# Layer 2's weight preparation moved from a block of its own into layer 1's turns

**Profiler page.** How to read it: one execution, slowest core, us unless ns; L and a number is a source line. 1 busy time by engine, 2 the same in 40 slices (tenths; PEclk the granted TensorE clock), 3 DMA queues, 4 the chain that set the end, 5 groups by cost and what they waited for, 6 DMA issues and landing times. The chain is left out here.

```text
span 2084.2 us, 44541 instructions
## 1 busy us (share of the span) xinstructions
PE 1630.6 (78%) x12728; PEld 1167.2 (56%) x12729; DVE 1161.1 (56%) x3735; ACT 896.5 (43%) x2117; POOL 562.5 (27%) x825
## 2 busy tenths in 40 slices
PE   1788888868999579989957788885655858888887
PEld 0555665633444357779945566564553646666565
DVE  3677777645565244434427677773441127677674
ACT  0466665643444323435525565552001214445444
POOL 1011111021333335522222323231651013333321
PEclk9899999989999879999978999997557879999999
DMA  6322332229900000012234434440002223434432
GB/s 221 77 63 66 71 76 61 62 82 290 291 4 1 1 15 29 31 42 62 62 105 95 90 89 92 94 84 3 28 8 80 78 73 90 98 76 93 97 76 47
DMA packets 213894, 161.74 MB, mean 78 GB/s; under 512 B 21981, under 2 KB 196927, under 8 KB 213414
## 3 DMA queue, kind: packets, MB, share of 16 engines
q1 hardware_dynamic: 197936, 134.16, 26.1%
q0 software_dynamic: 10496, 19.31, 3.9%
q10 hardware_dynamic: 5366, 7.09, 1.0%
HBM read 69.11 MB, written 92.80 MB: 78 GB/s over the span
## 5 line engine op out<-in xcount | busy, mean ns | idle before, releaser
L426 ACT ACTIVATE prob<-T 128x384 f32<-128x384 f32 (+1 forms) x768 | 363.1, 525 | 169.0 <-PE T L276 129.6
L541 DVE TENSOR_REDUCE rowmax<-S 128x1 f32<-128x256 f32 x512 | 210.8, 412 | 0.0
L540 DVE TENSOR_REDUCE rowmax<-S 128x1 f32<-128x128 f32 x512 | 144.3, 282 | 110.8 <-PE S L254 108.3
L543 DVE TENSOR_REDUCE rowmax<-S 128x2 f32<-128x512 f32 x256 | 164.2, 683 | 52.1 <-PE S L258 52.1
L235 PE MATMUL S<-tri,ident_b 128*128 128x256 bf16 x512 | 145.7, 285 | 52.9 <-DMA stack<-parts_dram 49.7
L235 PE MATMUL T<-tri,ident_b 128*128 128x256 bf16 x512 | 145.1, 283 | 53.6 <-DMA stack<-shift 42.6
L298 PE MATMUL O<-prob,vaug 128*32 128x256 f32 (+1 forms) x3072 | 185.9, 361 | 1.4 <-ACT prob L426 1.4
L414 ACT ACTIVATE oTn<-O 128x256 f32<-128x256 f32 x192 | 73.6, 383 | 195.1 <-PE O L298 193.3
L632 POOL TENSOR_TENSOR X<-X,gated 128x256 f32 (+1 forms) x48 | 34.9, 727 | 412.9 <-DVE gated L577 410.5
L254 PE MATMUL S<-stack 65*128 65x256 bf16 x512 | 143.9, 281 | 0.0
L274 PE MATMUL T<-stack 128*128 128x256 bf16 x512 | 143.6, 280 | 0.0
(11 more groups left out here) (400 smaller groups left out, 4100.6 us busy)
## 6 DMA issues: line engine op xcount, KB each, us to landing
stack<-parts_dram SPq DMA_DIRECT2D x192, 192.0 KB, 4.3
parts_dram<-parts SPq DMA_DIRECT2D x96, 192.0 KB, 2.3
sparse_x<-zeros SPq DMA_DIRECT2D x1, 16896.0 KB, 61.8
sparse_y<-zeros SPq DMA_DIRECT2D x1, 16896.0 KB, 121.1
parts_dram<-parts SPq DMA_DIRECT2D x96, 128.0 KB, 1.9
parts_dram<-parts SPq DMA_DIRECT2D x96, 64.0 KB, 1.7
prob<-sparse_x SPq DMA_DIRECT2D x72, 64.0 KB, 1.8
sparse_y<-prob POOLq DMA_DIRECT2D x72, 64.0 KB, 1.8
```

The lines of the kernel that those rows point to most:

```text
L426: act.activation(m.prob[:, h % PRING, 0:W], m.T[h % 2][:, 0:W], ACT.Exp, scale=scale)\
L540: dve.tensor_reduce(m.rowmax[:, 0, h:h + 1], S[:, 0:128], AX.X, ALU.max)
L541: r = dve.tensor_reduce(m.rowmax[:, 1, h:h + 1], S[:, 128:384], AX.X, ALU.max)
L543: r = dve.tensor_reduce(m.rowmax[:, :, h:h + 1], S[:, :].rearrange("p (k c) -> p k c", k=TT), AX.X, ALU.max)
```

**Timings so far.**

| what | us |
|---|---|
| median of 3 runs | 2079.02 (2078.63 to 2095.19) |
| profiled execution, its own time | 2085.84 |
| its span | 2084.2 |
| TensorE busy in the span | 1630.6 (78%) |
| VectorE busy | 1161.1 (56%) |
| ScalarE busy | 896.5 (43%) |
| GpSimd busy | 562.5 (27%) |
| layer 1, first statistics to last addition to X | 453.06 to 727.46 |
| first block, ScalarE's queue, first issue | 2.99 |
| the clearing operations of the old block (L2472 to L2478) | 739.13 to 741.76 |
| VectorE's wait for the router's logits in layer 2's first turn | 2.20 |
| a GpSimd operation on 128x1024 floats in layer 1 (L1516) | 1.04 |
| stalls of ScalarE's queue in the first block (two issues) | 5.38 and 4.89 |

**Computes.**

```python
# attention of layer 2: products of factors alone, independent of x
k_eff = (W_dq.T @ W_uq.T @ W_uk).reshape(nh, hs, kvl)
v_eff = (W_uv.T @ W_o.T).reshape(kvl, nh, hs).transpose(1, 0, 2)
c_kv = x @ W_dkv.T
q = (x @ W_dq.T @ W_uq.T).reshape(B, T, nh, hs).transpose(0, 2, 1, 3)
...
# experts of layer 2: the gain g multiplies the rows of W1
xn = _rmsnorm(x, g)
h = jnp.einsum('btc,ech->bteh', xn, W1) + b1
```

**Modification.** The six factor loads join the later loads of the first block, into a scratch tile that layer 1 uses only from turn 2 on. A class `LatentWeights` holds the products: TensorE issues them ahead of its turns in layer 1, VectorE does three moves ahead of its turns and three at the end of turn -2. GpSimd scales two of the ten experts at the end of each of the turns 0 to 4. The clearing of counts and gate buffers is done by VectorE in the first turn of `route_layer`, between the normalization and the routing, and ScalarE's first write to a gate buffer waits for it. The block `layer2_weights` is gone.

```diff
@@ route_layer
+        rows_dve = Steps(sem("rows_dve"), "clear0 clear1 ones0 ones1")
...
+                            act.wait_ge(rows_dve.sem, rows_dve.at(0, "ones1"))
...
+            def clear():
+                dve.memset(w.counts[:, :, :].rearrange("p k e -> p (k e)"), 0.0)
+                for gT in w.gT:
+                    dve.memset(gT, 0.0).then_inc(rows_dve.sem, 1)
+                dve.tensor_tensor(w.b2x[32:33, :], w.b2s[32:33, 0, :], w.b2s[32:33, 1, :], ALU.add)
+                dve.wait_ge(rows_dve.sem, rows_dve.at(0, "clear1"))
+                for gT in w.gT:
+                    dve.memset(gT[32:33, :], 1.0).then_inc(rows_dve.sem, 1)
...
+                    if cur is None:
+                        clear()
                     route(nxt, q, t)
@@ recurrent_layer
+        latent.open(sem)
...
+            latent.tensor(pe)
             pair_turns(body)
...
+                if t.t == -2:
+                    latent.last_moves(dve)
+            latent.first_moves(dve)
             pair_turns(body)
...
+                latent.gpsimd(pool, t.t)
             pair_turns(body)
@@ layer2
-    w.dq = m.prob[0:32, 4, 0:128]
...
-    load(w.dq[:, :], "L2_attn_W_dq", stage="layer2")
...
+    w.scratch = sb("scratch", [P, 1440 + 2 * SPARSE_TILES])
+    w.dq, w.uqT, w.dkv, w.keffT, w.veff = (w.scratch[0:32, P * i:P * i + P] for i in range(5))
+    w.uk, w.uv = (w.scratch[:, 640 + 32 * i:672 + 32 * i] for i in range(2))
+    w.oT, w.qT = (w.scratch[:, 704 + P * i:832 + P * i] for i in range(2))
+    load(w.dq, "L2_attn_W_dq")
...
+    load(w.oT, "L2_attn_W_oT")
@@
-def layer2_weights(nc, ctx, m, w, factors):
...
+class LatentWeights:
+    def __init__(self, m, w):
+        self.m, self.w = m, w
+    def open(self, sem):
+        self.pe = Steps(sem("latent_pe"), "q qT v k value rows")
+        self.dve = Steps(sem("latent_dve"), "q qT v k value rows")
+    def tensor(self, pe):
+        m, w = self.m, self.w
+        pe.matmul(m.S[0][:, 0:P], w.dq, w.uqT, start=True, stop=True).then_inc(self.pe.sem, 1)
+        pe.matmul(m.S[1][:, 0:P], w.uqT, w.dq, start=True, stop=True).then_inc(self.pe.sem, 1)
+        pe.matmul(m.T[0][0:32, 0:P], w.uv, w.oT, start=True, stop=True).then_inc(self.pe.sem, 1)
+        pe.wait_ge(self.dve.sem, self.dve.at(0, "v"))
+        pe.matmul(m.T[1][0:32, 0:P], w.uk, w.qT, start=True, stop=True).then_inc(self.pe.sem, 1)
+        pe.matmul(m.F[0][:, 0:P], w.dkv, w.veff, start=True, stop=True).then_inc(self.pe.sem, 1)
+        pe.wait_ge(self.dve.sem, self.dve.at(0, "k"))
+        pe.matmul(m.F[1][:, 0:P], w.dkv, w.keffT, start=True, stop=True).then_inc(self.pe.sem, 1)
+        pe.wait_ge(self.dve.sem, self.dve.at(0, "rows"))
+    def move(self, dve, name, dst, src, by=1.0):
+        dve.wait_ge(self.pe.sem, self.pe.at(0, name))
+        dve.tensor_scalar(dst, src, by, None, ALU.mult).then_inc(self.dve.sem, 1)
+    def first_moves(self, dve):
...
+        self.move(dve, "q", w.w["A"], m.S[0][:, 0:P])
+        self.move(dve, "qT", w.qT, m.S[1][:, 0:P])
+        self.move(dve, "v", w.veff, m.T[0][0:32, 0:P])
+    def last_moves(self, dve):
...
+        self.move(dve, "k", w.keffT.rearrange("p (d h) -> p h d", h=HEADS),
+                  m.T[1][0:32, 0:P].rearrange("p (h d) -> p h d", h=HEADS))
+        self.move(dve, "value", w.w["V"], m.F[0][:, 0:P], 0.5)
+        self.move(dve, "rows", w.w["B"], m.F[1][:, 0:P])
+    def gpsimd(self, pool, turn):
+        w = self.w
+        if 0 <= turn < 5:
+            experts = w.W1[:, 2 * turn:2 * turn + 2, :]
+            pool.tensor_scalar(experts, experts, w.g[:, 0:1] if turn == 0 else w.g[:, 1:2], None, ALU.mult)
@@ build
-        layer2_weights(nc, ctx, m, w2, loads["layer2"])
```

More of the change, by code:

```diff
@@ L871, in place @@
                    .then_inc(Q.sem, 1)
-            def tiles(b):
-                return m.X[:, bass.ds(G * b, G), :]
+            def clear():
[6 more added lines that the diff above has]
+                    dve.memset(gT[32:33, :], 1.0).then_inc(rows_dve.sem, 1)
             def body(t):
@@ L1122, in _, with recurrent_layer @@
                 pool.wait_ge(stored[r].sem, stored[r].at(SPARSE_TILES // RING - 1, "y"))
-def recurrent_layer(nc, m, w, store=None, prefetch=()):
+def recurrent_layer(nc, m, w, latent, store=None, prefetch=()):
     ctx = ExitStack()
@@ L2331, in sparse_buffers @@
     w.number, w.number_row = m.lists[:, at:at + SPARSE_TILES], m.lists[:, at + SPARSE_TILES:at + 2 * SPARSE_TILES]
-    w.scratch = hold = sb("scratch", [P, 1440 + 2 * SPARSE_TILES])
+    hold = w.scratch
     w.over = hold[:, 0:K * B * TT].rearrange("p (e j) -> p e j", e=K)
@@ L2410, in layer2 @@
     load(w.g[:, 1:2], "L2_ffn_g_routed", col=True)
-    w.dq = m.prob[0:32, 4, 0:128]
[L2413 to L2417, removed]
-    load(w.dq[:, :], "L2_attn_W_dq", stage="layer2")
[L2419 to L2426, removed]
+    w.scratch = sb("scratch", [P, 1440 + 2 * SPARSE_TILES])
[3 more added lines that the diff above has]
+    load(w.dq, "L2_attn_W_dq")
+    load(w.uqT, "L2_attn_W_uqT")
+    load(w.dkv, "L2_attn_W_dkv")
+    load(w.uk, "L2_attn_W_uk")
+    load(w.uv, "L2_attn_W_uv")
+    load(w.oT, "L2_attn_W_oT")
     w.w = {k: sb(k, [P, P]) for k in "ABV"}
@@ L2484, in build @@
         m = Memory(nc, ctx)
-        loads = {"first": [], "later": [], "layer2": []}
+        loads = {"first": [], "later": []}
         def load(dst, name, col=False, row=False, every=False, chunks=None, stage="first"):
@@ L2609, in build @@
         if 1 in layers:
-            recurrent_layer(nc, m, w1, store=args["out"] if layers[-1] == 1 else None,
+            recurrent_layer(nc, m, w1, LatentWeights(m, w2), store=args["out"] if layers[-1] == 1 else None,
                             prefetch=(clear_sparse, free_used))
-        layer2_weights(nc, ctx, m, w2, loads["layer2"])
         if 2 in layers:
```

**Predicted.** No engine's throughput was taken as the bound, but three seams where everything waits for one short chain. Terms: 2.8 + 3.6 + 0.4 + 0.3 - 14.2 = -7.1 us, so 2072.0 us, range 2068.0 to 2077.0.

**Outcome.** Faster: a run takes 0.67% less time than it did.

| | us |
|---|---|
| before, median of 12 runs | 2081.07 (2078.63 to 2095.19) |
| after, median of 12 runs | 2068.09 (2063.39 to 2075.1) |
| ratio | 0.9933 (95% interval 0.9913 to 0.9952) |
| profiled execution after, its own time and its span | 2066.06, 2064.4 |

The kernel became faster by 0.7%: 13.9 us by the ratio (10 to 18 us by its interval), where 7.1 us were forecast.

What follows compares the result with a forecast made beforehand.

Steps and rivals of the forecast that it cites:

- The main cause of the gain: Between layers 1 and 2: of 15.0 us, a block boundary of about 0.8 us stays, some 14.2 us go.
- Six more issues in ScalarE's queue: End of the first block: six issues at 0.46 to 0.49 us each put layer 0 back by about 2.8 us.
- Products ahead of layer 1's turns: Head of layer 1: products and moves delay first statistics and first transposes, estimated to add 3.6 us.
- Clearing in layer 2's first turn: Layer 2's first turn: 2.6 us of VectorE, 2.2 us of it within its wait for the logits; about 0.4 us added.
- Scaling on GpSimd: Ends of layer 1's turns: five scalings, about 1.04 us each, off the path within GpSimd's waits; 0.3 us allowed.
- The step that failed: Layers with unchanged code: the forecast's sum holds no term for them.
- The rival by which it would have become slower: First block and layer 1: longer queue stalls, 5 us, and scalings holding up turns, 5 us; 2082 us, given little chance.
- the one by which the loads cost nothing in the stalls: First block's queue: loads issued within the stalls cost nothing, giving 2069 us; no chance stated.

**Why the prediction was right in its sign and too small.**

The main cause of the gain is the one that the prediction named: a block of its own between layers 1 and 2 prepared layer 2's weights while nothing else ran. From layer 1's last addition to layer 2's first statistics 15.0 us stood on the path: 4.4 us of factor loads, 4.4 of products and moves, 3.1 of scaling, 2.6 of clearing, and its ends. After the change 0.75 us are left, 14.25 gone; the prediction said 14.2. Partial undoings bear it out: with the loads and products back in the old block the gap was 9.57 us and the kernel 0.33% faster than before, with the scaling alone put back between the layers 4.06 us and 0.24% faster, against 0.67% for the whole change.

What comes back elsewhere was sized well too, but for the time of one operation:
- Six more issues in ScalarE's queue, which ends the first block: forecast 2.8 us, measured 2.04 in the pair of traces and 2.25 over ten traces. The rate of one issue was right; the queue's two stalls, 5.47 and 4.89 us, fell on two of the new loads and were as long as before (5.38 and 4.89). The kernel before with six idle loads added, and the scratch tile moved for them, was slower by 0.27% (0.09% to 0.45%).
- Products ahead of layer 1's turns: forecast 3.6 us, measured 3.41. The first three moves hold VectorE's statistics back, and the last one TensorE's first transposes.
- Clearing in layer 2's first turn: forecast 0.4 us, measured 0.34.
- Scaling on GpSimd: one operation was forecast at 1.04 us, from another operation on as many elements, and took 2.86. The size was wrong by nearly three times, and the conclusion held only because GpSimd's waits had the room: behind a scaling it still waited 5.5 us for its next input (8.35 before). Layer 1 from its first transposes to its end took 270.8 us, as before (270.6), and 270.9 with the scaling taken out of it again; other traces, with the scaling in it or not, have up to 272.6.

These terms sum to -8.46 us in the pair of traces, 1.4 us beyond the forecast of -7.1.

The step that failed is one that the prediction put at nothing without a reason: that the layers whose code the change leaves alone keep their time. The kernel gained 13.9 us by the ratio (10 to 18), 5.5 us more than the places where the change acts account for. Nine kernels, with their traces, split this rest. It is not the tiles' place in SBUF (moving the scratch tile alone: ratio 1.0006), not the later start of layer 0 (six idle loads more: layer 0 took 406.9 us, against 406.8 without them), and not the block's absence (with loads and products still in the old block the short wait of layer 3, below, was there). It goes with the engine that scales the experts. In four variants of the kernel in which VectorE does it, the total lies 0.5 us above the sum of the places changed on average; in five measurements of four kernels in which GpSimd does it, 5.7 us below. Each single value has an interval of 3 to 5 us to either side, and the nearest two are both -2.5, so it is the averages that tell the groups apart. Putting only the scaling back on VectorE cost 8 to 9 us, of which the gap accounts for 3.3.

One part of this is seen directly, in the first turn of layer 3's attention. There SyncE issues the stores of a tile (`parts`) to DRAM and waits for them before it issues the loads (`stack`) that TensorE's score matmuls need. That wait was 2.1 to 2.5 us in all five traces with the scaling on VectorE and 1.2 to 1.3 us in all five with it on GpSimd, and TensorE's first score matmul came 20.3 and 18.7 us behind the stage's start on average: 1.6 us. The DMA queue q14, which the profile calls an instruction queue, shows what differs. With the long wait two of its packets, of 8 KB each, start 13.3 to 14.0 us behind the start of the stage, and the last packets of the store come behind both, up to 14.5 to 15.0 us. With the short wait one of the two starts at 1.9 to 2.2 us instead, while the queue that carries the stores is idle, and the store ends at 13.5 to 14.0 us. Behind SyncE's last issue the store thus takes 1.5 to 1.9 us to end, against 0.85 in all five others, on average 0.85 of the 1.1 us by which the waits differ. The Trainium skill, page "Runtime: NRT & Kernel Launch", section "Instruction fetch mechanics", says that an engine's code is fetched in blocks over a DMA queue of its own while the block before is executed, with a cost that is mostly hidden. The trace agrees that it is DMA traffic apart from the program's, though the profile lists two instruction queues (q8 and q14) for the five engines; in this turn, if the packet causes the wait, it was not hidden, by about 1 us.

Whose code the moved packet brings is argued, not shown. Six DMA issues less or more in SyncE's code left the wait as it was, both times. Taking the five scalings out of GpSimd's code and putting a block in brought the packet back from 2.0 to 13.8 us, and GpSimd's is the only code from which that took anything; and between the packet's two places GpSimd ends some five operations, as many as the change adds to its code, where VectorE ends some ten. That fits GpSimd's code. That the packet causes the wait rests on the order of the packets in ten traces, not on a run that moves the packet alone.

Behind that turn the difference in layer 3's attention grows from 1.6 us to 5.5 on average (386.7 against 381.2 us). TensorE's clock has two levels here, 1.2 and 2.4 GHz. It fell 10 to 11.5 us behind the stage's start, while TensorE waited for its data, and stayed low for 17.1 us in four of the five traces with the long wait, but for 13.7 in the fifth and in all five with the short one. What of the growth is the same cause and what is the clock's own variation stays open, the more as layer 0, which runs before any scaling, differs by 2.1 us between the same two groups of traces. That variation is large: the experts of layer 3, the same code in all, took 120.9 us with 13.6 us at the lower clock behind their first 22 us, 121.2 to 123.4 with 17, 124.4 to 125.7 with 20.5 and 127.2 with 23.9, and the two longest were one kernel with the scaling on VectorE and one with it on GpSimd. The Trainium skill, page "TensorE: Matmul & The Clock Gate", section "What's actually happening", calls the number of matmuls at the low clock variable from run to run of the same kernel; the traces agree (two of the changed kernel have 13.6 and 17.1 us at the lower clock in that stretch of the experts, and 120.9 and 122.5 us for the experts, 378.5 and 382.4 for the attention).

The rival by which it would have become slower (longer queue stalls, scalings that hold up their turns) did not happen: the two stalls were as long as before to within 0.1 us, and layer 1's turns lost 0.2 us in the pair of traces. Nor did the one by which the loads cost nothing in the stalls: the first block still grew by 2.0 us.

The range, 2068 to 2077 us, was too narrow for this. It covered errors of the terms, which were 0.8 us at most, and not what the untouched layers do, where two traces of the changed kernel differ by 4 us in one stage.

**What to carry to other kernels.**

Work that depends on no data and stands in a block of its own costs its full length. Moving it under the wait at a layer's head or into an engine's idle time returned 14.25 of 15.0 us here and cost 5.8 elsewhere, so count both: sum the changes from the timeline, place by place, and take the price of a moved operation from the very form it will have. Then widen the range by what the unchanged rest of the program can do, since moving five operations from one engine's code to another's went with a packet of code that came 12 us earlier, in a stage some 1,000 us later; a second measurement of the changed kernel and an undoing of each part tell the two apart. Preparatory loads belong on the queue that does not end the block: on SyncE's queue, whose last issue before the change ended 16 us ahead of the block's end, the six loads let layer 0 start at 38.9 us instead of 41.9, though in the total this stayed within the noise.

**What the runs showed of the hardware that was not expected.**

- GpSimd's scaling of 128x1024 floats by a value of each partition took 2.86 us, five times out of five; its scaling by a constant of as many elements (layer 1's spikes) 1.04. VectorE did the first form in 0.74.
- SyncE's wait for the same stores was 1.2 to 1.3 or 2.1 to 2.5 us, in ten of ten traces by the engine that had done the scaling some 1,000 us earlier.
- In the long waits the last packets of a store came behind two 8 KB packets of the instruction queue q14, after a pause of 0.3 to 0.4 us; in the short ones one of the two had come 12 us earlier.
- Layer 0's length varied from 405.6 to 411.1 us over ten traces, though its code is the same in all.
